# Second stage's result crosses partition halves once in full and is split behind that; slices of preparation move ahead of the first sample's sums

## The edit

Stage u's result: before, every one of eight copies out of the accumulator (four on each engine) wrote 64 partitions, and the full value z_f and the rounded value z_h were both made from the accumulator. After, ScalarE writes sample 0's full value into both partition halves of z_f and rounds it in one copy over 128 partitions; VectorE does the same for sample 1, and then subtracts both. VectorE's slices 0 to 19 stand ahead of the first sample's conv_out, ScalarE's behind the second sample's scaling; one of ScalarE's (slice 13, a logarithm) stands between v_high and z_high. TensorE's dense product is cut at other places between the stages.

```diff
@@ ScalarE
 def z_high(j):
     act.wait_ge(s["u_acc"], j + 1)
-    for h in range(2):
-        if h:
-            act.wait_ge(s["z_own"], 4 * j + 2)
-        for i in range(2):
-            nc.scalar.activation(z_h[half(i), h, 0:4 - i, :], u_ps[half(h), i::2, :], ACT.Copy,
-                                 scale=lam1_pairs[half(h), bass.ds(j, 1)]).then_inc(s["z_hi"], 1)
+    for i in range(2):
+        nc.scalar.activation(z_f[half(i), 0, 0:4 - i, :], u_ps[half(0), i::2, :], ACT.Copy,
+                             scale=lam1_pairs[half(0), bass.ds(j, 1)]).then_inc(s["z_own"], 1)
+    act.wait_ge(s["z_own"], 2 * j + 2)
+    nc.scalar.copy(z_h[:, 0, :, :], z_f[:, 0, :, :]).then_inc(s["z_hi"], 1)
...
-def compose_high(j):
+def compose_high(j, step=None):
     v_high(j)
+    if step == 13:
+        prep_prior()
     z_high(j)
     t_high(j)
...
 def body(j, step=None, composed=False, last=False):
     if not composed:
-        compose_high(j)
+        compose_high(j, step)
...
     x_next(j, 0, last)
+    sum_scaled(j, 1)
     if step is not None:
         prep(step)
-    sum_scaled(j, 1)
     x_next(j, 1, last)
@@ VectorE
 def z_low(j):
     dve.wait_ge(s["u_acc"], j + 1)
-    for h in (1, 0):
-        if not h:
-            dve.wait_ge(s["z_hi"], 4 * j + 2)
-        for i in range(2):
-            v.tensor_scalar(z_f[half(i), h, 0:4 - i, :], u_ps[half(h), i::2, :],
-                            lam1_pairs[half(h), bass.ds(j, 1)], None, ALU.mult).then_inc(s["z_own"], 1)
+    for i in range(2):
+        v.tensor_scalar(z_f[half(i), 1, 0:4 - i, :], u_ps[half(1), i::2, :],
+                        lam1_pairs[half(1), bass.ds(j, 1)], None, ALU.mult).then_inc(s["z_dve"], 1)
+    dve.wait_ge(s["z_dve"], 3 * j + 2)
+    v.tensor_copy(z_h[:, 1, :, :], z_f[:, 1, :, :]).then_inc(s["z_dve"], 1)
     for h in range(2):
-        dve.wait_ge(s["z_own"], 4 * j + 4)
-        dve.wait_ge(s["z_hi"], 4 * j + 2 * h + 2)
+        if h:
+            dve.wait_ge(s["z_dve"], 3 * j + 3)
+        else:
+            dve.wait_ge(s["z_hi"], j + 1)
         v.tensor_tensor(z_l[:, h, :, :], z_f[:, h, :, :], z_h[:, h, :, :].bitcast(F32), ALU.subtract
                         ).then_inc(s["z_ready"], 1)
...
 def body(j, step=None, composed=False):
...
+    if step is not None and step < PREPS:
+        prep(step)
     conv_out(j, 0)
     if not composed:
         w2_low(ly, j + 1)
-    if step is not None:
+    if step == PREPS:
         prep(step)
     conv_out(j, 1)
@@ TensorE, first layer
-    ffn(ly, j - 1, 0, 8)
+    ffn(ly, j - 1, 0, 9)
...
-    ffn(ly, j - 1, 8, 19)
+    ffn(ly, j - 1, 9, 19)
@@ TensorE, second layer
-    ffn(ly, j - 1, 13, 30)
+    ffn(ly, j - 1, 13, 28)
...
-    ffn(ly, j - 1, 30, 50)
+    ffn(ly, j - 1, 28, 49)
...
-    ffn(ly, j - 1, 50, 60)
+    ffn(ly, j - 1, 49, 60)
```

More of the change, by code:

```diff
@@ L234, in build @@
                  "edge_ready bias_acc bias_ready fw_acc fw_hi fw_ready chain "
-                 "x_load res_load d_made x_hi x_ready w2_hi w2_low v_acc v_hi v_ready u_acc z_hi z_own z_ready t_acc g_made t_hi "
+                 "x_load res_load d_made x_hi x_ready w2_hi w2_low v_acc v_hi v_ready u_acc z_own z_hi z_dve z_ready t_acc g_made t_hi "
                  "t_ready blur_ready base_ready w1_placed mst_ready split_hi split_ready t_lo t_side p_acc p_scaled conv_acc c_mid c_edge ct_acc ct_hi ct_ready ffn_acc ffn_out stored").split()
@@ L504, in prep @@
                     prep_m2(ly)
-                elif i == 13:
-                    prep_prior()
                 elif i == PREPS:
@@ L975, in _ @@
                         v.memset(tw[h][half(0), :, 0, 1, :].bitcast(F32), 0.0)
-                    for t in (z_f[:, :, :, :], z_h[:, :, :, :].bitcast(F32)):
-                        v.memset(t[half(1), :, 3, :], 0.0)
+                    v.memset(z_f[half(1), :, 3, :], 0.0)
                     link(v.memset(bb[:, :].bitcast(F32), 0.0))
```

## The computation

```python
def _layer(x, style, w, b, mw, mb, typ):
    s = style @ mw.T + mb
    weight = SCALE * w * s[:, None, :, None]
    demod = lax.rsqrt(jnp.sum(weight * weight, axis=(2, 3)) + EPS)
    weight = weight * demod[:, :, None, None]
    ...                       # 'same' / 'upsample' + blur / blur + 'downsample'
def _cond(x, style, ...):     # the same for L0 and L1, own weights
    out = x
    for i, typ in enumerate(('same', 'upsample', 'same', 'downsample')):
        out = _layer(out, style, weights[i], biases[i], mod_w[i], mod_b[i], typ)
    return out

x = x + einsum('bsd,ed->bse', L0_cond(x), identity)
h = L1_cond(x)
y = einsum('bth,oh->bto', h, W_base) + b_base
contribs = einsum('bter,eor->bteo', einsum('bth,erh->bter', h, A), Bm) * SCALING
alpha = softmax(log(prior + EPS) + logits, axis=-1)
x = x + y + einsum('bteo,bte->bto', contribs, alpha)
```

## Baseline

| What | Before |
|---|---|
| time of the profiled execution / its span | 1552.18 us / 1550.4 us |
| granted TensorE clock, mean | 0.992 |
| PE busy | 1492.3 us (96%) |
| DVE (VectorE) busy | 1048.9 us (68%) |
| ACT (ScalarE) busy | 753.1 us (49%) |
| POOL (GpSimd) busy | 463.4 us (30%) |
| ACT z_h, L571, 64x256, one | 442 ns, x256 |
| DVE z_f, L1072, 64x256, one | 450 ns, x256 |

### Profiler output for the unedited kernel

How to read it: one execution, slowest core, us unless ns; L and a number is a source line. 1 busy time by engine, 2 the same in 40 slices (tenths; PEclk the granted TensorE clock), 3 DMA queues, 4 the chain that set the end, 5 groups by cost and what they waited for, 6 DMA issues and landing times.

```text
span 1550.4 us, 28590 instructions
## 1 busy us (share of the span) xinstructions
PE 1492.3 (96%) x9655; PEld 1382.8 (89%) x9655; DVE 1048.9 (68%) x2447; ACT 753.1 (49%) x1675; POOL 463.4 (30%) x537
## 2 busy tenths in 40 slices
PE   4889998999999999999998999999999999999998
PEld 4678887887888878888887999999999999999998
DVE  7746667776664665656577677777777777776774
ACT  3434544544544545554444455455545544554552
POOL 2223323323323323332331233233223323332330
PEclk9989999999999999999999999999999999999999
DMA  5252332332342342343342323432342343233321
GB/s 106 82 138 68 99 109 69 96 109 70 95 109 78 86 109 82 81 108 108 105 152 70 97 67 108 108 87 75 108 108 73 90 108 101 64 105 108 90 72 68
DMA packets 54356, 145.99 MB, mean 94 GB/s; under 512 B 17233, under 2 KB 19345, under 8 KB 54306
## 3 DMA queue, kind: packets, MB, share of 16 engines
q1 hardware_dynamic: 53616, 144.96, 34.5%
q10 hardware_dynamic: 690, 0.37, 0.1%
HBM read 111.75 MB, written 33.55 MB: 94 GB/s over the span
## 4 chain that ended last, share of the span: by engine, by line
PE 88%; DVE 8%; issue 2%; ACT 1%; POOL 1%; DMA 0%; DVEq 0%; SPq 0%; ACTq 0%; POOLq 0%
PE bank L1381 45%; PE bank L1230 12%; PE bank L1232 11%; PE bank L1231 11%; PE bank L1518 4%; PE bank L1396 1%; DVE conv_buf L1107 1%; DVE conv_buf L1109 1%; PE bank L1455 1%; DVE w_l L890 0%; PE bank L1446 0%; DVE fw_l L994 0%; PE bank L1427 0%; DMA win<-in_L_cond_weights_dram 0%; DVE down L803 0%
## 5 line engine op out<-in xcount | busy, mean ns | idle before, releaser
L1381 PE MATMUL bank<-fw_h,ct_h 128*128 128x512 f32 (+2 forms) x1280 | 457.3, 357 | 0.5 <-DVE xout L962 0.5
L1381 PE MATMUL bank<-fw_h,ct_l 128*128 128x512 f32 (+2 forms) x1280 | 455.8, 356 | 0.0
L1381 PE MATMUL bank<-fw_l,ct_h 128*128 128x512 f32 (+2 forms) x1280 | 452.3, 353 | 0.0
L387 POOL COPY conv_buf<-edge 128x4 f32 (+1 forms) x128 | 20.5, 188 | 872.4 <-DVE tw L1095 872.0
L1381 PEld LDWEIGHTS bank<-fw_h,ct_l 128*128 128x128 f32 x1280 | 241.7, 189 | 20.1
L1381 PEld LDWEIGHTS bank<-fw_h,ct_h 128*128 128x128 f32 x1280 | 242.1, 189 | 17.9 <-issue 0.8
L1381 PEld LDWEIGHTS bank<-fw_l,ct_h 128*128 128x128 f32 x1280 | 242.0, 189 | 17.5
L571 ACT ACTIVATE z_h<-bank,lam_pairs 64x256 fp32r<-64x256 f32 (+1 forms) x256 | 113.2, 442 | 181.3 <-PE bank L1232 165.2
L1072 DVE TENSOR_SCALAR z_f<-bank,lam_pairs 64x256 f32<-64x256 f32 (+1 forms) x256 | 115.1, 450 | 117.5 <-PE bank L1232 110.2
L378 POOL TENSOR_TENSOR d_l<-d_f,d_h 128x512 fp32r<-128x512 f32 x128 | 154.9, 1210 | 132.3 <-ACT d_h L549 132.1
L1230 PE MATMUL bank<-d_h,tw 128*128 128x256 f32 x640 | 181.5, 284 | 0.0
(11 more groups left out here) (219 smaller groups left out, 3089.9 us busy)
## 6 DMA issues: line engine op xcount, KB each, us to landing
xraw<-in_x_dram SPq DMA_DIRECT2D x32, 512.0 KB, 6.5
xres<-in_x_dram SPq DMA_DIRECT2D x32, 512.0 KB, 4.2
x_dram<-xout SPq DMA_DIRECT2D x32, 512.0 KB, 3.0
xraw<-x_dram SPq DMA_DIRECT2D x32, 512.0 KB, 6.4
xres<-x_dram SPq DMA_DIRECT2D x32, 512.0 KB, 4.1
out_dram<-xout SPq DMA_DIRECT2D x32, 512.0 KB, 2.9
xraw<-in_x_dram SPq DMA_DIRECT2D x32, 511.5 KB, 8.0
xraw<-x_dram SPq DMA_DIRECT2D x32, 511.5 KB, 7.8
```

The source lines that it names most:

```text
L1381: last = mm(ffn_ps[e][:, 0:cols.stop - cols.start], ctf((ct_h, ct_h, ct_l)[part], k), (fw_h, fw_l, fw_h)[part][:, k, cols], start=not k an ...
```

## A guess before measuring

TensorE was taken to bound the kernel, so only its standstill could be won: -16.0 us of slice waits, +2 left over, -2 for the clock, 0 for the split, giving 1534.5 us, range 1530 to 1541 us.

## On the chip

Faster: a run takes 1.5% less time than it did.

The changed kernel takes 1528.2 us (median of six runs, 1525.79 to 1529.44), the kernel before beside it 1551.07 us: a ratio of 0.9845, 95% interval 0.9831 to 0.9858. The profiled execution took 1527.27 us.

The account below looks back on a forecast made before the run.

Parts of the forecast that it names:

- the new split: Second stage: saves VectorE and ScalarE about half a microsecond a pair, but TensorE does not wait there in steady pairs; 0.
- its 16 us: 100 to 600 us, before the turns of line 1518: 11 TensorE waits put down to slices, 16.0 us, most to vanish.
- but for 2 us: Beside the slices: only the longest waits keep some 0.5 to 1 us each, 2 us in all.
- The idle time in front of the first sample's sums: VectorE, pair with the slice at 352 us: idle 2.3 us waiting for TensorE, so a slice up to 2.3 us longer is hidden.
- the lower clock behind long waits: Products behind the two or three longest slice waits: they run at a lower clock; without those waits, 2 us won back.

## Looking back

### Why the prediction was wrong

**The main cause.** The kernel became 22.9 us faster above all because the second stage's result reaches stage t sooner. That part alone, in the kernel before, took 1536.7 us against 1551.57 us, a ratio of 0.9896. Before, TensorE stood 0.31 us ahead of stage t in every steady pair of the first layer, because eight copies out of the accumulator, each 64 partitions wide, four on ScalarE and four on VectorE, took 2.74 us up to the low part; with two such copies and one rounding over 128 partitions on each engine it is 2.14 us. On VectorE four copies of 1.93 us together became two of 0.95 us and a rounding of 0.29 us. With the split alone the 21 pairs beside the preparation took 4.6 us less, the 8 steady ones behind them 2.6 us, and each of the second layer's pairs fell from 22.40 to 22.30 us, some 3 us in 29 pairs; some 3 us of its 14.9 us lie at the start, most of which is left open below.

**The step that failed.** The prediction gave the new split 0, because TensorE did not wait there in the steady pairs; its 16 us were to come from the slices of preparation. The list of waits of TensorE's matmuls does show nothing there: it is empty between 600 and 760 us. The weight loads' list for the same stretch has 3.4 us for stage t's operand and 2.7 us for stage u's in 7 pairs. The dense product ahead of stage t is recorded as 0.40 us long, though such products start 0.23 us apart, so most of a stall behind it lies under its recorded end and is not counted as idle. In the chain it is plain: the first product of stage t takes 0.39 us of the path where the next ones take 0.12 us. In the second layer neither list shows the stall, and only the chain does: 0.22 us for that product before (at 1047.38 us) against 0.12 us for the next. That the forecast lay only 6.3 us off is luck: moved alone, the slices gave 8.3 us where the sum had 16, and the split, which it had at nothing, gave 14.9 us. The Trainium skill, Perfetto Trace Analysis, section "Tensor Engine Instruction (MATMUL, LD_WEIGHTS)", says that TensorE's end times in a profile are a model and not a measurement; this trace fits that, with matmuls recorded as 0.28 us long starting every 0.12 us, but does not prove it.

**The borders, priced at nothing.** The sum had no term for the new borders, the places where TensorE's dense product is cut between the stages. In the first layer one product more ahead of stage u takes most of the 0.23 us stall there away, and stage t has one product less ahead of it; in the second layer stage t has two less. The old split could not afford that: the borders moved alone took 1566.63 us, a ratio of 1.0101; the first layer's pair stayed at 21.70 us and the second layer's grew to 22.72 us. Behind the new split they are right: with both the pair is 21.13 us instead of 21.37 us, and the kernel took 1533.29 us instead of 1536.7 us; the intervals of these two overlap, so it is the pair's time in the trace that carries this.

**The slices, the mechanism right and the size too large.** The prediction let the 16 us of waits beside the slices go but for 2 us. Moved alone, the slices gave 1543.3 us, a ratio of 0.9946, and 9.4 us of waits stayed; on top of the split and the borders they took the ratio from 0.9885 to 0.9845. The idle time in front of the first sample's sums was there, 2.3 us in the pair whose slice of 5.3 us gave the longest wait. But the slice had stood beside GpSimd's subtractions for the next pair, and with the slice moved ahead line 889, VectorE's low part of the next pair's second weight, stands beside them too. Its two operations, between the two samples' sums, took 2.14 us in that pair where before they took 0.61 us. So 1.5 us of the 2.3 us were lost behind the slice, and TensorE's wait fell only from 3.1 us to 2.2 us. With that line moved behind the second sample's sums, and GpSimd as it was, the waits fell from 9.4 us to 1.2 us and the kernel took 1516.49 us. With GpSimd's subtractions cut to 8 columns the line went back to 344 ns for each operation, the slice became shorter too, no wait was left in a pair with a slice, and the kernel took 1509.27 us.

The Trainium skill, SBUF — State Buffer, section "SBUF: two separate sides", says that VectorE operations with two SBUF inputs and GpSimd's operations that read SBUF exclude each other on a pair of ports for the whole instruction. The trace agrees: line 889 has both inputs in SBUF and went from 0.34 us up to 1.28 us in that pair, while the samples' sums of line 1106, with one input from the accumulator, took 480 ns in the kernel before and 481 ns after.

**The clock.** The prediction took 2 us back for the lower clock behind long waits. The waits that stayed were the long ones, so nothing came back: before, the products were slower behind two of the five longest waits of the slices, after behind three of the four that stayed. From 256.2 to 258.8 us, right behind the wait of one long slice, the kernel after was granted 0.50 of the clock, the level of 1.2 GHz. In its chain the nine products behind the turns take over 3 us after three of the four long slices, and 2.09 us behind a turn without a wait:

```profile
256.67 3.14 PE bank L1382 x9
...
348.44 3.31 PE bank L1382 x9
370.76 2.09 PE bank L1382 x9
...
553.86 3.02 PE bank L1382 x9
```

**What stays open.** The start was 1.7 to 6.3 us shorter than before in the profile of every kernel tried, also of those that leave the second stage alone. So I do not put the 3.6 us there down to the change as a whole. One piece can be placed: TensorE's wait for the low parts of the dense product's weights, 4.4 us at the start and 4.8 us in the passage between the layers before, is 2.5 to 2.6 us and 3.0 us in the kernels with the new split, and 4.3 us and 4.8 us in the two without it. The rest of the start, and of the 2.9 us by which the passage is shorter, stays open. So does what each half of the new split does by itself, the fewer copies and the fewer waits of one engine for the other.

### What to carry to other kernels

When matmuls overlap, look for TensorE's stalls in the starts of its products and in the waits of its weight loads; some stand in neither list, and the chain shows them as a first product that takes longer than the next. Stalls of 0.1 to 0.5 us in every pair were worth some 10 us here with the split alone, against 6.6 us of waits that moving the slices removed. How much work to put between two dependent stages is decided by how long the other engines need there: shorten that path first, and move the work second. Two products less ahead of stage t cost 0.32 us in each of the second layer's pairs with the old path, and nothing with the new one. Before moving VectorE's work into its idle time, see what GpSimd does then, and which of VectorE's operations on SBUF data will stand beside it.

### What the hardware showed that I had not expected

The same two-input operation of VectorE over 128x128 took 344 ns in the mean with GpSimd's subtractions cut short and 686 ns in the mean with them, up to 1.28 us in the longest slices and 1.33 us in a shorter one. VectorE's line in the kernel after, 95-560 us (busy us, mean ns):

```profile
L889 DVE SCALAR_TENSOR_TENSOR w_l<-w_st,lam,w_h 128x128 fp32r<-128x128 f32 x40 | 25.9, 686 | 0.0
```

An operation with one input was stretched too: in the pair of the 5.3 us slice a multiplication over 128x384 (line 801, later 800) took 1.14 us before, beside GpSimd's subtraction, and 0.30 us after, when it ended before GpSimd's subtractions began.

GpSimd pays as well: its two subtractions d_f took 3.30 us together in that pair, and 2.65 us before, when no slice ran beside them.
